# Cross attention of a decoder layer: bias of the values as a product of depth one on TensorE, copy of the values on ScalarE

## The chip, the cores and the metric

The kernel runs on one core of a Trainium2 chip. The metric is the device time of one launch in microseconds. The core has TensorE (PE in the profile, PEld for its weight loads), VectorE (DVE), ScalarE (ACT), GpSimd (POOL) and SyncE (SP), each with its own instruction stream; they wait for each other on semaphores.

## The reference, cut to what matters

A decoder layer on x of 128 sequences of 64 tokens of 128 features (8192 tokens): self attention with 16 heads and a convolution over the heads, cross attention with one head on a context of the same shape, a mixture of eight experts of which each token takes two, each followed by a residual sum and a layernorm. The part around the change is the cross attention:

```python
Q = jnp.einsum('bsd,de->bse', query, Wq) + bq
K = jnp.einsum('bsd,de->bse', key, Wk) + bk
V = jnp.einsum('bsd,de->bse', value, Wv) + bv
scores = jnp.einsum('bqe,bke->bqk', Q, K) * scale
attn = jax.nn.softmax(scores, axis=-1)
return jnp.einsum('bqk,bkv->bqv', attn, V)
```

All is float32; the biases of the cross attention are not zero.

## The kernel before, in words

The program has five blocks one after the other: constants (`prepare`), self attention, cross attention, experts, and the last sum with its layernorm. An engine enters a block when all have left the one before.

The cross attention works on 16 units of 4 tiles (512 tokens). Every engine runs a `body(i, p)` for the iterations i = 0 to 20, in which each step works on another unit (`stage(i, lag, UNITS)` gives unit i - lag, or nothing outside 0 to 15; p is the parity of the buffers). Iterations 0 to 7 are written out, the others up to 15 are a loop over pairs, and the rest is written out again. In iteration i:

- TensorE: scores of unit i-2 (L932), transposes of the weights of i-3 (L941), transposes of x and of the context of unit i (L894, L902), product for the queries of i-1 (L908), output products of i-3 (L955), ranks for the router of i-5 (L983 to L989), products for the keys (L913) and the values (L919) of i-1, transposes of the normalised rows of i-4 (L964) and their router products (L973, eight columns each).
- ScalarE: copy of the transposed weights (L1082), exponent (L1077), copies of the two transposes (L1060, L1065), queries and keys with their biases (L1070, L1073), two copies into the rows for the experts (L1093), the root of the layernorm of i-3 (L1040, L1042), copy of the transpose for the router (`copy_x2T`, L1087), the layernorm itself (`layernorm_apply`, L1049, four instructions), a copy of it (L1055), and the fetch of x for the transposes of unit i+1 (`fetch_x1`, L1034).
- VectorE: ordering of the router's scores, subtraction of the largest score, router arithmetic, the residual sum of i-3 (L1170) and its moments, places of the rows (L1256), the factor of the layernorm (`bias_of_line`, L1191), the bias of the values of i-1 (`bias_v`, L1144), the softmax's sum and division (L1158 to L1163), and last the copy of the router's scores of i-4 (`copy_gate`, L1195).
- GpSimd: eight indirect DMAs per unit (L872) that scatter the rows of unit i-5, behind a small instruction (L869) that waits for the places.

Every engine works through its stream in order, so an instruction that waits holds all that stands behind it. Three waits close the ring from one iteration to the next: the scores (L932) wait for `copy_gate` of the iteration before, since both results lie in one PSUM bank; the x transposes (L894) wait for `fetch_x1`, the last step of ScalarE's body; and the residual sum (L1170) waits for the output products (L955). The values lie in one PSUM bank (`ps_v`), so the next unit's value products wait until they have been read.

Of the kernel before, what the change touches and what calls it, by code (L numbers as in the profile page):

```python
# [11 lines left out]
ALU = mybir.AluOpType  # L12
# [570 lines left out]
def prepare(nc, ps, consts, dram):  # L583

    with ExitStack() as ctx:
# [65 lines left out]
        @block.gpsimd  # L651
        def _(pool):
            nc.gpsimd.memset(consts["ident"][:], 0.0).then_inc(zero, 1)
            nc.gpsimd.memset(consts["mhalf"][:], -0.5)
            nc.gpsimd.memset(consts["eps"][:], EPS)
            nc.gpsimd.memset(consts["ones_b"][:], 1.0).then_inc(zero, 1)

            nc.gpsimd.iota(places[:], pattern=[[TOP, T], [1, TOP]], base=0, channel_multiplier=TOP * T)
            nc.gpsimd.iota(counts[:], pattern=[[1, NT]], base=0, channel_multiplier=0).then_inc(zero, 1)
            pool.wait_ge(zero, 3)  # L660
            nc.gpsimd.affine_select(out=consts["ident"][:], in_=consts["ident"][:], compare_op=ALU.not_equal,
                                    fill=1.0, base=0, pattern=[[-1, P]], channel_multiplier=1
                                    ).then_inc(identity_made, 1)

            nc.gpsimd.affine_select(out=consts["below_b"][:], in_=consts["ones_b"][:], compare_op=ALU.is_gt,
                                    fill=0.0, base=0, pattern=[[1, P]], channel_multiplier=-1)
# [35 lines left out]
def cross_attention(nc, ps, consts, dram, x_all, rows, carried, tile_row, tile_weights, w_all):  # L702
# [11 lines left out]
    with ExitStack() as ctx:  # L714
# [171 lines left out]
        def _(pe):  # L886
# [23 lines left out]
            def kv_products(u, p):  # L910
                pe.wait_ge(cT_sb, u + 1)
                need(pe, k_sb, u)
                nc.tensor.matmul(ps_k, consts["xwk"][:], cT[p][:], start=True, stop=True).then_inc(k_mm, 1)  # L913
                need(pe, v_sb, u)
                for r in range(PR):
                    for b in range(BT):
                        for h in range(2):
                            c = (2 * r + h) * P + b * S
                            last = nc.tensor.matmul(ps_v[64 * h:64 * h + 64, (BT * r + b) * D:(BT * r + b + 1) * D],  # L919
                                                    cT[p][:, c:c + S], consts["xwv"][:], start=True, stop=True)  # L920
                last.then_inc(v_mm, 1)

            def scores(w, p):
# [106 lines left out]
        def _(act):  # L1030
# [36 lines left out]
            def copy_qk(u, p):  # L1067
# [4 lines left out]
                act.wait_ge(k_mm, u + 1)  # L1072
                nc.scalar.activation(kT[p][:], ps_k, ACT.Identity, bias=consts["xbk"][:]).then_inc(k_sb, 1)  # L1073

            def exponent(w, p):
                act.wait_ge(sub_done, w + 1)
                nc.scalar.activation(probs[p][:], probs[p][:], ACT.Exp).then_inc(exp_done, 1)  # L1077
# [22 lines left out]
            def body(i, p):  # L1100
# [12 lines left out]
                    fill_rows(w, 1 - p)  # L1113
                if (w := stage(i, 3, UNITS)) is not None:
                    root(w, 1 - p)
                if (w := stage(i, 4, UNITS)) is not None:
                    copy_x2T(w)
                if (w := stage(i, 3, UNITS)) is not None:
# [14 lines left out]
        def _(dve):  # L1133
# [3 lines left out]

            from_choice, absolute_from_choice = (
                bass.AP(of, 0, [[TG * (E + 1), P], [E + 1, TG], [1, TOP], [1, E]]) for of in (ordered, absolute))

            def bias_v(u, p):
                dve.wait_ge(v_mm, u + 1)
                need(dve, o_mm, u - 1)
                nc.vector.tensor_tensor(v[p][:].rearrange("p r b e -> p (r b) e"),  # L1144
                                        ps_v.rearrange("p (n e) -> p n e", e=D),
                                        consts["xbv"].unsqueeze(1).to_broadcast([P, TG, D]),
                                        ALU.add).then_inc(v_sb, 1)

            def subtract_top(w, p):
                dve.wait_ge(s_mm, w + 1)  # L1150
# [107 lines left out]
            def body(i, p):  # L1258
                if (w := stage(i, 5, UNITS)) is not None:
                    order_scores(w)  # L1260
                if (w := stage(i, 2, UNITS)) is not None:
                    subtract_top(w, p)
                if (w := stage(i, 5, UNITS)) is not None:
                    near_scores(w)
                    count_rows(w)
                if (w := stage(i, 3, UNITS)) is not None:
                    layernorm_stats(w, 1 - p)
                    moments_out(w, 1 - p)
                if (w := stage(i, 5, UNITS)) is not None:
                    mixer_weights(w, 1 - p)  # L1270
                    row_places(w, 1 - p)
                if (w := stage(i, 3, UNITS)) is not None:
                    bias_of_line(w, 1 - p)
                if (u := stage(i, 1, UNITS)) is not None:
                    bias_v(u, 1 - p)
                if (w := stage(i, 2, UNITS)) is not None:
                    normalise(w, p)
                if (w := stage(i, 4, UNITS)) is not None:
                    copy_gate(w)
# [342 lines left out]
def decoder(nc, dram):  # L1622
    with ExitStack() as ctx:
        def tile(name, shape, dt=F32):
# [9 lines left out]
                  "bk": [P, 1], "xbk": [P, 1], "cb": [P, H], "cw": [P, H, KS], "cwb": [P, H], "wqT": [P, P], "wkT": [P, P],  # L1634
                  "wvT": [P, P], "woT": [P, P], "mhalf": [P, 4], "eps": [P, 4],
                  "xwq": [P, P], "xwk": [P, P], "xwv": [P, P], "gateT": [P, E],
                  "ones_b": [P, P], "below_b": [P, P], "tokens": [P, T, TOP], "numbers": [P, NT],
                  "experts": [P, E], "upto": [P, E, E]}
        consts = {n: tile("c_" + n, shape, BF16 if n.endswith("_b") else F32)[:] for n, shape in shapes.items()}
        consts["ready"] = ctx.enter_context(nc.semaphore("constants_ready"))  # L1640
# [30 lines left out]
```

## Time and profile before

| | |
|---|---|
| median of 3 runs | 1173.74 us (1172.59 to 1173.8) |
| profiled execution | 1174.37 us, of it 1172.6 us span |
| mean granted TensorE clock | 0.93 of full |
| cross attention | about 503 to 732 us of the span |
| busy shares: PE, PEld, DVE, ACT, POOL | 87%, 65%, 72%, 65%, 48% |

The shares are those of all five blocks together. What one step of the cross attention is worth is read from the timeline of its iterations, where a row gives the start in us, the time it took, engine, line, operation and tiles, how many instructions were merged into it, and in brackets the idle time of its engine before it and what ended that.

### The profile page before, as it was taken

The numbers are of one execution on the slowest core, as the hardware profiler recorded it, in microseconds if no ns is written. First come the engines' busy times: TensorE is split into PE (matmuls) and PEld (weight loads), VectorE is DVE, ScalarE is ACT, GpSimd is POOL, SyncE is SP. The second block draws the span as 40 slices with busy tenths as digits, with TensorE's granted clock in tenths as the row PEclk, the third lists the DMA queues.
The fourth block names the chain that finished last, engine by engine and source line by source line (L and its number), as shares of the span: only waits on it lengthen the run. The fifth ranks groups of instructions, "written<-read, shape, count | busy, mean of one in ns | idle before, by whom it ended". The sixth has DMA issues, their size and how long they took to land. (4 is left out here: it accounts for less than half of the span.)

```text
span 1172.6 us, 29528 instructions
## 1 busy us (share of the span) xinstructions
PE 1024.0 (87%) x9223; PEld 765.4 (65%) x9223; DVE 841.5 (72%) x2225; ACT 760.2 (65%) x1432; POOL 563.8 (48%) x769
## 2 busy tenths in 40 slices
PE   2799999999999999768787844999999999999965
PEld 1355555555555555545555534999999999999921
DVE  2799999999999999426777775565656566666547
ACT  2688888888888888456766554555555555555526
POOL 2545555555555555002666676244444444444434
PEclk9799999999999999878787757899999999999988
DMA  2000000000000000042333111111111111111167
GB/s 49 10 11 10 10 10 9 9 9 9 9 9 9 9 0 1 1 135 69 92 120 99 49 51 62 47 51 46 47 46 47 45 49 45 46 47 45 35 191 242
DMA packets 70808, 55.11 MB, mean 47 GB/s; under 512 B 11206, under 2 KB 63568, under 8 KB 70752
## 3 DMA queue, kind: packets, MB, share of 16 engines
q1 hardware_dynamic: 50560, 33.13, 10.1%
q0 software_dynamic: 8416, 16.93, 4.3%
q10 hardware_dynamic: 11776, 4.36, 1.4%
q8 instruction: 28, 0.46, 0.2%
q14 instruction: 28, 0.23, 0.1%
HBM read 32.68 MB, written 22.16 MB: 47 GB/s over the span
## 5 line engine op out<-in xcount | busy, mean ns | idle before, releaser
L495 DVE SCALAR_TENSOR_TENSOR near<-ps,c_cw,near 128x512 f32<-128x512 f32 x256 | 177.3, 743 | 21.8 <-ACT near L403 21.8
L1479 DVE TENSOR_TENSOR f_hidden<-ps,f_silu 128x512 f32<-128x512 f32 x135 | 93.4, 692 | 130.1 <-ACT f_silu L1454 112.9
L1386 POOL DMA_INDIRECT results<-f_y,f_place x135 | 134.9, 999 | 33.6 <-POOL f_gate L1384 19.9
L1449 ACT COPY f_w<-w_all 128x512 f32 x135 | 83.5, 619 | 98.4 <-PE ps L1424 97.4
L271 PE MATMUL ps<-near,qT 128*64 128x512 f32 x512 | 138.1, 618 | 10.5 <-DVE near L503 10.5
L872 POOL DMA_INDIRECT rows<-row,to x128 | 124.3, 971 | 42.2 <-issue 40.7
L1410 PE MATMUL ps<-f_xT,f_w 128*128 128x128 f32 x1080 | 144.2, 277 | 0.0
L1415 PE MATMUL ps<-f_xT,f_w 128*128 128x128 f32 x1080 | 143.5, 276 | 0.0
L1424 PE MATMUL ps<-f_w,f_hidden 128*128 128x128 f32 x1080 | 142.7, 275 | 0.0
L177 POOL TENSOR_TENSOR near<-kpad,c_cw 128x1024 f32<-128x1024 f32 x64 | 121.9, 1926 | 28.8 <-ACT kpad L384 28.8
L1410 PEld LDWEIGHTS ps<-f_xT,f_w 128*128 128x128 f32 x1080 | 133.1, 194 | 0.0
L1415 PEld LDWEIGHTS ps<-f_xT,f_w 128*128 128x128 f32 x1080 | 132.3, 193 | 0.0
L1424 PEld LDWEIGHTS ps<-f_w,f_hidden 128*128 128x128 f32 x1080 | 131.2, 192 | 0.1
L1384 POOL TENSOR_TENSOR f_gate<-f_nought 1x1 f32<-1x1 f32 x135 | 24.9, 185 | 192.1 <-DVE f_y L1486 192.0
L1472 DVE COPY f_w<-w_all 128x1024 f32 x135 | 94.8, 702 | 31.4 <-issue 28.7
L271 PE MATMUL ps<-far,qT 128*64 128x384 f32 x512 | 105.2, 489 | 0.0
L403 ACT ACTIVATE near<-kpad,c_cwb,c_cw 128x512 f32<-128x512 f32 x128 | 97.4, 808 | 2.3
L1454 ACT ACTIVATE f_silu<-ps 128x512 f32<-128x512 f32 x135 | 80.6, 597 | 23.5 <-PE ps L1410 22.7
L416 ACT ACTIVATE probs<-probs 128x1024 f32<-128x1024 f32 x64 | 67.5, 1054 | 43.7 <-DVE probs L517 41.5
L421 ACT COPY probsT<-ps 128x512 f32<-128x512 f32 x128 | 73.7, 576 | 26.9 <-PE ps L283 26.8
L517 DVE TENSOR_TENSOR probs<-ps,shift 128x1024 f32<-128x1024 f32 x64 | 78.3, 1223 | 14.0 <-POOL shift L197 12.8
L294 PEld LDWEIGHTS ps<-vbd,probsT 128*64 128x64 f32 x2048 | 71.4, 140 | 22.3 <-issue 20.8
(208 smaller groups left out, 1902.1 us busy)
## 6 DMA issues: line engine op xcount, KB each, us to landing
f_row<-rows SPq DMA_DIRECT2D x135, 65.0 KB, 1.8
c_parts<-results SPq DMA_DIRECT2D x16, 512.0 KB, 5.1
w_natural<-in_L_ffn_w SPq DMA_DIRECT2D x24, 256.0 KB
x_in<-in_x SPq DMA_DIRECT2D x16, 256.0 KB, 2.8
ctx_in<-in_ctx SPq DMA_DIRECT2D x16, 256.0 KB, 3.2
out<-c_done ACTq DMA_DIRECT2D x16, 256.0 KB, 4.9
results<-f_y,f_place POOLq DMA_INDIRECT x135, 2.3
rows<-row,to POOLq DMA_INDIRECT x128
```

The lines of the kernel that those rows point to most:

```text
L177: return nc.gpsimd.tensor_tensor(to[half][:, :, j:j + 2, :], kpad[p][:, :, t:t + S].unsqueeze(2).to_broadcast([P, NB, 2, S]), consts["cw"] ...
L271: last = nc.tensor.matmul(ps_s[s][64 * b:64 * b + 64, 0:columns], qT[p][:, (BT * s + b) * S:(BT * s + b + 1) * S], keys[half][:, BT * s + ...
L403: nc.scalar.activation(near[half][:, :, j, :], kpad[p][:, :, 0:S], ACT.Identity, bias=consts["cwb"][:, o:o + 1], scale=consts["cw"][:, o, ...
L495: nc.vector.scalar_tensor_tensor(out=near[half][:, :, j, :], in0=ps_k, scalar=consts["cw"][:, o, 1:2], in1=near[half][:, :, j, :], op0=ALU ...
L872: pool.indirect_dma_start(rows, bass.IndirectOffsetOnAxis(to[p][:, t, n:n + 1], 0), row[p][:, t, n, :], None).then_inc(scattered[p], 16)
L1386: pool.indirect_dma_start(results, bass.IndirectOffsetOnAxis(place[s][:, 0:1], 0), y[s][:], None, bounds_check=last_place, oob_is_err=Fals ...
L1410: last = nc.tensor.matmul(ps_1[p][:, cols], w13[p][:, 0, cols], xT[p][:], start=True, stop=True)
L1415: last = nc.tensor.matmul(ps_3[p][:, cols], w13[p][:, 1, cols], xT[p][:], start=True, stop=True)
L1424: last = nc.tensor.matmul(ps_y[p], hidden[p][:, cols], w2[p][:, cols], start=(f == 0), stop=(f == FC - 1))
L1449: nc.scalar.copy(w2[p][:], w_all[:, bass.ds(at + 2 * F, F)]).then_inc(w2_copied, 1)
L1472: nc.vector.tensor_copy(w13[p][:].rearrange("p m f -> p (m f)"), w_all[:, bass.ds(at, 2 * F)]).then_inc(w13_copied, 1)
L1479: nc.vector.tensor_tensor(hidden[p][:], ps_3[p], silu[p][:], ALU.mult).then_inc(hidden_done, 1)
```

## The change

`bias_v` goes from VectorE's stream. In its place TensorE writes the bias into the bank of the values ahead of the value products: one product of depth one, a row of ones (128 columns) against the row of the bias, repeated four times (512 columns), and the value products add to it (`start=False`). ScalarE gets `copy_v`, which copies the bank into the tile of the values; it stands behind the root and ahead of the copy of the transpose for the router. A constant of ones in float32 is made in `prepare`.

```diff
+            nc.gpsimd.memset(consts["ones_f"][:], 1.0)
             nc.gpsimd.memset(consts["ones_b"][:], 1.0).then_inc(zero, 1)
...
                 need(pe, v_sb, u)
+                nc.tensor.matmul(ps_v, consts["ones_f"][0:1, :], consts["xbv"][0:1, :].unsqueeze(1).to_broadcast([1, TG, D]),
+                                 start=True, stop=False, skip_group_check=True)
                 for r in range(PR):
                     for b in range(BT):
                         for h in range(2):
                             c = (2 * r + h) * P + b * S
                             last = nc.tensor.matmul(ps_v[64 * h:64 * h + 64, (BT * r + b) * D:(BT * r + b + 1) * D],
-                                                    cT[p][:, c:c + S], consts["xwv"][:], start=True, stop=True)
+                                                    cT[p][:, c:c + S], consts["xwv"][:], start=False, stop=True,
+                                                    skip_group_check=True)
...
+            def copy_v(u, p):
+                act.wait_ge(v_mm, u + 1)
+                need(act, o_mm, u - 1)
+                nc.scalar.copy(v[p][:].rearrange("p r b e -> p (r b e)"), ps_v).then_inc(v_sb, 1)
...
                 if (w := stage(i, 3, UNITS)) is not None:
                     root(w, 1 - p)
+                if (u := stage(i, 1, UNITS)) is not None:
+                    copy_v(u, 1 - p)
                 if (w := stage(i, 4, UNITS)) is not None:
                     copy_x2T(w)
...
-            def bias_v(u, p):
-                dve.wait_ge(v_mm, u + 1)
-                need(dve, o_mm, u - 1)
-                nc.vector.tensor_tensor(v[p][:].rearrange("p r b e -> p (r b) e"),
-                                        ps_v.rearrange("p (n e) -> p n e", e=D),
-                                        consts["xbv"].unsqueeze(1).to_broadcast([P, TG, D]),
-                                        ALU.add).then_inc(v_sb, 1)
...
-                if (u := stage(i, 1, UNITS)) is not None:
-                    bias_v(u, 1 - p)
```

TensorE, iteration 5, from the output products to the router products. Before (`xv` are the values, `ctxT` the transposed context, `x2T` the transpose for the router):

```order
L955 MATMUL ps<-xv,xprobsT 64x128 x8
L983 MATMUL ps<-carried_b,c_ones_b 128x32
L986 MATMUL ps<-both_b,c_ones_b 128x24
L986 MATMUL ps<-both_b,c_ones_b 128x16
L986 MATMUL ps<-both_b,c_ones_b 128x8
L989 MATMUL ps<-both_b,c_below_b 128x32
L913 MATMUL ps<-ctxT,c_xwk 128x512
L919 MATMUL ps<-c_xwv,ctxT 64x128 x8
L964 MATMUL ps<-c_ident,x_1 128x128 x4
L973 MATMUL ps<-c_gateT,x2T 128x8 x4
```

And now:

```order
L959 MATMUL ps<-xv,xprobsT 64x128 x8
L987 MATMUL ps<-carried_b,c_ones_b 128x32
L990 MATMUL ps<-both_b,c_ones_b 128x24
L990 MATMUL ps<-both_b,c_ones_b 128x16
L990 MATMUL ps<-both_b,c_ones_b 128x8
L993 MATMUL ps<-both_b,c_below_b 128x32
L914 MATMUL ps<-ctxT,c_xwk 128x512
L916 MATMUL ps<-c_xbv,c_ones_f 128x512
L922 MATMUL ps<-c_xwv,ctxT 64x128 x8
L968 MATMUL ps<-c_ident,x_1 128x128 x4
L977 MATMUL ps<-c_gateT,x2T 128x8 x4
```

One product of 512 columns stands between the keys' and the values', ahead of the transposes and the router's products; nothing ahead of the output products has moved.

ScalarE, iteration 5, from the keys to the fetch. Before:

```order
L1073 ACTIVATE xkT<-ps,c_xbk 128x512
L1093 COPY row<-x_all 128x4x128 x2
L1040 ACTIVATE xlog<-xveps 128x4
L1042 ACTIVATE xrstd<-xlog 128x4
L1087 COPY x2T<-ps 128x512
L1049 ACTIVATE x_0<-xres,xbias,xrstd 128x128 x4
L1055 COPY x_all<-x_0 128x512
L1034 COPY x_0<-x_all 128x512
```

And now:

```order
L1077 ACTIVATE xkT<-ps,c_xbk 128x512
L1102 COPY row<-x_all 128x4x128 x2
L1044 ACTIVATE xlog<-xveps 128x4
L1046 ACTIVATE xrstd<-xlog 128x4
L1082 COPY xv<-ps 128x512
L1096 COPY x2T<-ps 128x512
L1053 ACTIVATE x_0<-xres,xbias,xrstd 128x128 x4
L1059 COPY x_all<-x_0 128x512
L1038 COPY x_0<-x_all 128x512
```

The copy of the values stands ahead of the layernorm and the fetch; in iterations 1 and 2 it stands directly between the keys and the fetch, since the steps between them have no unit yet.

VectorE, iteration 5, from the places to the copy of the router's scores. Before:

```order
L1256 TENSOR_TENSOR to<-region,offset 128x8
L1191 TENSOR_TENSOR xbias<-xminus,xrstd 128x4
L1144 TENSOR_TENSOR xv<-ps,c_xbv 128x512
L1158 TENSOR_REDUCE xtotal<-xprobs 128x4
L1160 RECIPROCAL xinverse<-xtotal 128x4
L1163 TENSOR_TENSOR xweights<-xprobs,xinverse 128x256
L1195 COPY gates<-ps 128x32
```

And now:

```order
L1259 TENSOR_TENSOR to<-region,offset 128x8
L1194 TENSOR_TENSOR xbias<-xminus,xrstd 128x4
L1161 TENSOR_REDUCE xtotal<-xprobs 128x4
L1163 RECIPROCAL xinverse<-xtotal 128x4
L1166 TENSOR_TENSOR xweights<-xprobs,xinverse 128x256
L1198 COPY gates<-ps 128x32
```

The one instruction of 512 columns between the factor of the layernorm and the softmax's sum is gone.

## Rows read from the trace of the kernel before

**Rows 1.** The page, busy time, share of the span and number of instructions of each engine.

```profile
PE 1024.0 (87%) x9223; PEld 765.4 (65%) x9223; DVE 841.5 (72%) x2225; ACT 760.2 (65%) x1432; POOL 563.8 (48%) x769
```

**Rows 2.** Windows: length, busy PE, PEld, DVE, ACT, POOL, then granted clock, DMA share, GB/s.

```profile
549.11:665.54 116.43, 92.59 (x790) 64.85 (x790) 88.26 (x501) 80.29 (x181) 79.61 (x91) 0.79 0.30 92
594.81:607.28 12.47, 10.06 (x79) 6.86 (x79) 8.79 (x51) 7.90 (x19) 7.85 (x10) 0.75 0.21 64
607.28:618.55 11.27, 8.84 (x79) 6.27 (x79) 8.86 (x51) 8.13 (x19) 7.97 (x10) 0.83 0.45 140
```

**Rows 3.** Timeline of iteration 13 and the start of 14, all engines.

```profile
636.45 1.10 PE L913 MATMUL ps<-ctxT,c_xwk 128*128 128x512 f32 x2
...
636.56 0.69 DVE L1170 TENSOR_TENSOR xres<-ps,x_all 128x512 f32<-128x512 f32 x1 [1.18 <-PE ps L955]
...
637.48 1.09 PE L919 MATMUL ps<-c_xwv,ctxT 128*64 128x128 f32 x16
...
638.51 0.66 PE L964 MATMUL ps<-c_ident,x 128*128 128x128 f32 x4
...
639.55 0.57 ACT L1087 COPY x2T<-ps 128x512 f32<-128x512 f32 x1
...
640.17 1.06 PE L973 MATMUL ps<-c_gateT,x2T 128*128 128x8 f32 x8 [1.01 <-ACT x2T L1087]
...
640.73 0.69 DVE L1144 TENSOR_TENSOR xv<-ps,c_xbv 128x512 f32<-128x512 f32 x1
640.74 1.65 ACT L1049 ACTIVATE x<-xres,xbias,xrstd 128x128 f32<-128x128 f32 x4 [0.62 <-DVE xbias L1191]
...
642.33 0.18 DVE L1195 COPY gates<-ps 128x32 f32<-128x32 f32 x1
...
642.57 1.12 PE L932 MATMUL ps<-xkT,xqT 128*64 128x64 f32 x16 [1.34 <-DVE gates L1195]
...
643.04 0.61 ACT L1034 COPY x<-x_all 128x512 f32 x1
...
644.10 1.06 PE L894 MATMUL ps<-c_ident,x 128*128 128x128 f32 x4
...
644.65 0.42 ACT L1077 ACTIVATE xprobs<-xprobs 128x256 f32<-128x256 f32 x1
...
645.20 0.59 ACT L1060 COPY x1T<-ps 128x512 f32<-128x512 f32 x1
...
647.58 0.69 DVE L1170 TENSOR_TENSOR xres<-ps,x_all 128x512 f32<-128x512 f32 x1 [0.69 <-PE ps L955]
```

**Rows 4.** Timeline, iteration 1, TensorE and ScalarE.

```profile
513.18 1.09 PE L919 MATMUL ps<-c_xwv,ctxT 128*64 128x128 f32 x16
...
513.88 0.61 ACT L1034 COPY x<-x_all 128x512 f32<-128x512 f32 x1
```

**Rows 5.** Timeline, iteration 3, TensorE and ScalarE.

```profile
524.12 1.09 PE L919 MATMUL ps<-c_xwv,ctxT 128*64 128x128 f32 x16
...
526.24 1.65 ACT L1049 ACTIVATE x<-xres,xbias,xrstd 128x128 f32<-128x128 f32 x4 [0.23 <-DVE xbias L1191]
```

**Rows 6.** Timeline, iteration 4, TensorE and ScalarE.

```profile
535.29 0.66 PE L964 MATMUL ps<-c_ident,x 128*128 128x128 f32 x4
...
536.07 0.57 ACT L1087 COPY x2T<-ps 128x512 f32<-128x512 f32 x1
...
536.53 1.65 ACT L1049 ACTIVATE x<-xres,xbias,xrstd 128x128 f32<-128x128 f32 x4
```

**Rows 7.** Timeline, GpSimd's scatter of a late unit.

```profile
685.75 0.18 POOL L869 TENSOR_TENSOR xgate<-xnought 1x1 f32<-1x1 f32 x1
```

**Rows 8.** Timeline, first transposes of the constants.

```profile
5.73 1.08 PE L695 MATMUL ps<-c_ident,attn_natural 128*128 128x128 f32 x4 [5.73 <-DMA gate_natural<-in_L_ffn_gate_w]
```

**Rows 9.** Windows: end of iteration 4's products to the next scores, and after.

```profile
535.95:538.20 2.25, 1.06 (x8) 0.99 (x9) 1.84 (x7) 2.22 (x6) 0.00 (x0) 1.00 0.00 0
539.80:541.00 1.20, 1.20 (x8) 1.20 (x7) 1.00 (x6) 0.69 (x2) 0.00 (x0) 0.50 0.00 0
```

More of the change, by code:

```diff
@@ L1636, in decoder @@
                   "xwq": [P, P], "xwk": [P, P], "xwv": [P, P], "gateT": [P, E],
-                  "ones_b": [P, P], "below_b": [P, P], "tokens": [P, T, TOP], "numbers": [P, NT],
+                  "ones_b": [P, P], "ones_f": [P, P], "below_b": [P, P], "tokens": [P, T, TOP], "numbers": [P, NT],
                   "experts": [P, E], "upto": [P, E, E]}
```

## The prediction

> **What bounds the kernel now.** I began with the page: TensorE is busy for 87% of the span, no other engine above 72% [rows 1]. That is a mean over five blocks, and only the cross attention changes, so I read the granted clock and the busy time of its iterations by windows. From one copy of the router's scores to the tenth after it 116.43 us pass, 11.64 an iteration; TensorE is busy 80% of that, VectorE 76%, ScalarE 69%, at a mean clock of 0.79 [rows 2]. No engine is full, so a chain of waits closes from one iteration to the next. I followed it in the timeline of iteration 13, starting at the residual sum, 636.56 [rows 3]:
>
> - VectorE has router work and the factor of the layernorm (it ends at 640.70: at 640.74 ScalarE's layernorm starts, released by it after 0.62 us idle). Then come `bias_v` (640.73, 0.69 us), the softmax, and the copy of the router's scores at 642.33. The scores start at 642.57; TensorE had been idle 1.34 us for them.
> - ScalarE has the layernorm (640.74), its copy, and the fetch of x, 643.04 to 643.65.
> - TensorE's x transposes need both, the scores ahead of them in its stream and the fetched x. They run at 644.10. The copy of their result (645.20) has a second condition, the exponent ahead of it, which ends at 645.07 and hangs on VectorE. From that copy to the next residual sum it is 2.38 us.
>
> So two chains run side by side from the factor of the layernorm, and `bias_v` is in one of them. ScalarE's is ready at 643.65, 0.45 us before the transposes ran. A second thing in these rows is the clock. A long iteration of 12.47 us shows a mean clock of 0.75, a short one of 11.27 shows 0.83 [rows 2]; 0.5 is the level of 1.2 GHz, 1.0 that of 2.4.
>
> **The change, part by part.**
>
> *Removed:* one sum of 0.69 us per iteration on VectorE. The copy of the router's scores could come at 641.64 instead of 642.33 [rows 3].
>
> *Added on TensorE:* a product of 512 columns in float32. The nearest row is the keys' product, also 512 columns: it starts at 636.45 and the value products follow at 637.48, so 1.03 us at full clock [rows 3]. No row shows a depth of one. Bounds: half of it if only one of the two passes that the row counts were needed, 0.52; twice if it falls at the low level, 2.06. I take 1.03, since everything but the depth is the same. The Trainium skill states the same for small depths (TensorE: Matmul & The Clock Gate, section Why this matters for your kernels: a single product of small K takes as long as one of full K); no row of this trace shows it.
>
> *Added on ScalarE:* a copy of 128x512 from PSUM, 0.57 to 0.59 us by the two copies [rows 3].
>
> *In a steady iteration* the value products end at 637.48 + 1.09 + 1.03 = 639.60, and 0.06 later ScalarE starts the copy, at 639.66; it had just become free (639.55 plus the wait's latency). The router's transposes end at 638.51 + 0.66 + 1.03 = 640.20, so their copy starts at 640.26 instead of 639.55. The layernorm follows such a copy after 0.46 us [rows 6], so at 640.72: just ahead of the 640.74 that VectorE allows. The new work on ScalarE is hidden by the 0.62 us that it waited, with nothing left over: whatever the product costs above 1.03 goes into the fetch one for one. The router's products start 0.62 after the copy, at 640.88, end at 641.94, and the copy of the scores follows at 642.00. That is 0.33 earlier than before, not 0.69, since it now waits for TensorE. Scores and x transposes go to 642.24 and 643.77, against a fetch ready at 643.65. So 0.3 us is gained where the scores run at low clock, as here. Where they run at full clock the fetch decides already and nothing is gained. I count 5 iterations of the first kind: -1.5 us. Iterations 5 to 7, whose layernorm is allowed earlier, lose some 0.1 each: +0.3.
>
> *The first iterations* have not this cover. In iteration 1 the value products ended at 514.27 and the fetch started at 513.88, behind the keys [rows 4]. Now `copy_v` stands ahead of it: it starts at 514.27 + 1.03 + 0.06 = 515.36, ends at 515.94, and the fetch starts there, +2.06. I put the x transposes at +1.9, since TensorE's own stream held them a little beyond the fetch before. Iteration 2 has the same order, but what followed it waited for a softmax behind `bias_v`, which is gone; I estimate +0.3, between nothing and the 1.03 of its product. In iteration 3 the copy starts at 524.12 + 1.09 + 1.03 + 0.06 = 526.30 and the layernorm 0.58 later, against 526.24 [rows 5]: +0.6. In iteration 4 it starts at 535.29 + 0.07 + 1.09 = 536.45 (the transposes overlap the value products' end by 0.07), the next copy waits for the transposes until 537.04, the layernorm starts at 537.50 against 536.53 [rows 6]: +1.0. Sum: +3.8, with iterations 5 to 7 +4.1.
>
> *The last iterations* cost nothing. Iteration 16 delays the layernorm, but the block ends with GpSimd's scatter, which at 685.75 begins with no idle ahead of it [rows 7]; if that cover failed it would be 0.6. *The constant* is a fill on GpSimd next to DMAs that TensorE waits for until 5.73 [rows 8]: nothing, at most 0.2.
>
> *The clock.* Before, the dense products end at 639.17 and begin again at 642.57; in these 3.40 us there are only router products of eight columns [rows 3]. Now it is 640.20 to 642.24, 2.04 us. With full clock throughout, the period would be: to the router's copy 5.44 (642.00 - 636.56), to the end of the exponent 2.74 (645.07 - 642.33), 0.04 to the copy, 2.38 to the next sum: 10.60 instead of 11.64, -1.04 an iteration. How often does the clock now hold? Iteration 4 of before is a sample: its stretch from the transposes to the next scores is only 2.25 us, 1.06 of it busy, at full clock; and by 539.8 the clock is at half all the same [rows 9]. So a short stretch alone does not save it. But long iterations of 12.47 should become rare, and in some the drop should not come. I take half of the possible gain, 0.5 in each of 11 iterations: -5.5, which includes the 1.5 above.
>
> The Trainium skill speaks for more (same page and section: gaps between bursts of matmuls make the clock fall, and short ones don't). By that rule the shortened stretch keeps the clock up, which is the second case below; by rows 9 it needn't.
>
> **Sum.** +4.1 - 5.5 = -1.4 on the profiled 1174.37, 1173.0. That execution was 0.6 above the median of 1173.74, so 1172.3 as a median.
>
> **The rivals.**
>
> 1. *The forecast:* start-up cost and clock gain nearly cancel. Own range 1170.5 to 1175.5. Chance 0.43.
> 2. *The clock stays up* in nearly all iterations: 4.1 - 11 x 1.04 = -7.3, so 1166.4. For it: the light stretch shrinks by 1.4 us. Against it: rows 9. Chance 0.25.
> 3. *Slower: the start-up isn't paid back.* Place: iterations 1 to 4, where the layernorm or the fetch waits behind `copy_v` on ScalarE, and with it all TensorE work. Price +4.1. If the clock keeps its pattern only the 1.5 comes back: +2.6, 1176.3; at a product of 1.3 us instead of 1.03, another 0.27 in 12 iterations, 1179.5. It decides as soon as the 11 steady iterations give back less than about 0.15 each. Chance 0.27.
> 4. *VectorE's chain alone counts:* the full 0.69 in 11 iterations and no start-up cost, -7.6, 1166.1. Against it: the fetch ends only 0.45 before the transposes, and the router's products come later. Chance 0.05.
>
> **How the numbers follow.** A measurement here can tell 0.2%, 2.35 us. Of the first case 0.34 lies within that, 0.07 below and 0.02 above; the second and fourth are faster; of the third 0.02 is within it. Faster 0.37, same 0.36, slower 0.27. The range runs from just above the second case to between the two figures of the third: 1167 to 1178, with about 0.1 left out on either side. The bound of a dearer product (2.06) would go beyond it, the cheap one (0.52) would take some 1.5 us from the first iterations and stays in.
>
> **What would show it.** After the change: the product and its follower 1.03 us apart; x transposes of iteration 2 some 1.9 us later after the block's start, those of iteration 5 some 3.8; layernorm within 0.1 of its factor from iteration 8 on; VectorE idle some 0.3 us for the router's products ahead of its copy; steady period about 11.1 us with a mean clock near 0.85 to 0.9. The prediction is wrong if the product costs more, if the clock holds throughout or not at all, or if the copy makes the fetch late in the steady iterations.

## The result and the profile after

| | before | after |
|---|---|---|
| median | 1173.16 us (4 runs) | 1163.37 us (4 runs, 1161.77 to 1164.47) |
| ratio | | 0.9917, 95% interval 0.9903 to 0.9932 |
| span of the profiled execution | 1172.6 us | 1160.0 us |
| clock, residual sum of iteration 5 to that of 16 | 0.79 in 127.55 us | 0.95 in 112.02 us |

Faster by 0.83%, and outside the range on record (1167 to 1178). The two profiled executions lie further apart than the medians, 12.6 us against 9.8, since that of before was slower than its median and that of the changed kernel faster: what follows on single parts is read from this pair. The page of the changed kernel, its first rows (PEclk is the granted clock of 40 equal slices in tenths):

```profile
span 1160.0 us, 29589 instructions
...
PE 1022.6 (88%) x9255; PEld 757.2 (65%) x9255; DVE 831.9 (72%) x2209; ACT 768.9 (66%) x1448; POOL 565.3 (49%) x770
...
PEclk9899999999999999869999957999999999999988
```

Against [rows 1] TensorE executes 32 more rows (two for each of 16 products) and yet is busy 1.4 us less: its other matmuls run faster. The page's shares tell no more. The windows of the changed kernel do (length, busy time of the engines, granted clock, DMA share, GB/s): iterations 5 to 16, then one iteration whose clock held and one whose clock fell.

```profile
545.15:657.17 112.02, 97.14 (x889) 61.46 (x887) 90.46 (x539) 91.69 (x207) 83.12 (x95) 0.95 0.34 106
576.11:585.97 9.86, 8.29 (x82) 5.13 (x81) 8.21 (x50) 8.46 (x19) 7.55 (x9) 1.00 0.27 83
558.00:568.90 10.90, 9.85 (x84) 6.83 (x81) 8.22 (x52) 8.65 (x20) 8.59 (x10) 0.84 0.43 124
```

An iteration takes 112.02 / 11 = 10.18 us, where before it took 127.55 / 11 = 11.60. Eight of the eleven ran at a clock of 1.00, in 9.61 to 10.26 us (9.90 in the mean); the other three showed 0.84 and took 10.9 to 11.0. Before, none of the eleven was above 0.85. Now the timeline of the iteration that holds, which answers to [rows 3]:

```profile
576.11 0.69 DVE L1173 TENSOR_TENSOR xres<-ps,x_all 128x512 f32<-128x512 f32 x1 [0.15 <-issue]
...
576.80 1.12 PE L916 MATMUL ps<-c_xbv,c_ones_f 1*128 1x512 f32 x2
...
577.85 1.09 PE L922 MATMUL ps<-c_xwv,ctxT 128*64 128x128 f32 x16
...
578.99 0.59 ACT L1082 COPY xv<-ps 128x512 f32<-128x512 f32 x1
...
579.57 0.59 ACT L1096 COPY x2T<-ps 128x512 f32<-128x512 f32 x1
...
580.06 0.16 DVE L1194 TENSOR_TENSOR xbias<-xminus,xrstd 128x4 f32<-128x4 f32 x1
580.21 0.97 PEld L977 LDWEIGHTS ps<-c_gateT,x2T 128*128 128x128 f32 x8 [0.91 <-ACT x2T L1096]
580.21 1.06 PE L977 MATMUL ps<-c_gateT,x2T 128*128 128x8 f32 x8 [0.67 <-ACT x2T L1096]
580.26 1.65 ACT L1053 ACTIVATE x<-xres,xbias,xrstd 128x128 f32<-128x128 f32 x4
...
581.47 0.18 DVE L1198 COPY gates<-ps 128x32 f32<-128x32 f32 x1
...
581.80 0.69 PE L936 MATMUL ps<-xkT,xqT 128*64 128x64 f32 x16 [0.53 <-DVE gates L1198]
...
583.22 0.66 PE L895 MATMUL ps<-c_ident,x 128*128 128x128 f32 x4 [0.37 <-ACT x L1038]
...
583.71 0.60 PE L903 MATMUL ps<-c_ident,ctx_in 128*128 128x128 f32 x4
...
583.98 0.57 ACT L1064 COPY x1T<-ps 128x512 f32<-128x512 f32 x1
...
585.97 0.69 DVE L1173 TENSOR_TENSOR xres<-ps,x_all 128x512 f32<-128x512 f32 x1 [0.16 <-PE ps L959]
```

The product and its follower are 1.05 us apart, the copy of the values takes 0.59, and the layernorm starts 0.04 after its factor: all as costed. What differs is on the right-hand side of the iteration: the scores take 0.69 us, where they took 1.12 in [rows 3], the x transposes 0.66 instead of 1.06, those of the context 0.60 instead of 0.88. The x transposes are now released by the fetch. The row of the context transposes before was this one:

```profile
644.96 0.88 PE L902 MATMUL ps<-c_ident,ctx_in 128*128 128x128 f32 x4
```

The places where the clock fell in the changed kernel look like this one (TensorE):

```profile
590.29 1.06 PE L977 MATMUL ps<-c_gateT,x2T 128*128 128x8 f32 x8 [0.68 <-ACT x2T L1096]
591.63 1.12 PE L936 MATMUL ps<-xkT,xqT 128*64 128x64 f32 x16 [0.28 <-DVE gates L1198]
592.68 0.69 PE L945 MATMUL ps<-c_ident,xweights 128*128 128x128 f32 x2
593.22 1.11 PE L895 MATMUL ps<-c_ident,x 128*128 128x128 f32 x4
```

Such rows come at four of the twelve scores between 549 and 664 us; before, the scores or the transposes behind them were slow in every iteration. Among the waits two rows fell most. The kernel before, 543.66 to 671.21 (us in total, times, longest):

```profile
DVE xres L1170 <- PE ps L955: 16.6, 12, 2.2
PE ps L932 <- DVE gates L1195: 14.8, 11, 1.8
```

The changed kernel, 545.15 to 657.17:

```profile
ACT xkT L1077 <- PE ps L914: 12.0, 11, 1.2
...
PE ps L936 <- DVE gates L1198: 3.9, 11, 0.5
DVE xres L1173 <- PE ps L959: 3.6, 6, 0.9
DVE gates L1198 <- PE ps L977: 3.2, 9, 0.6
```

GpSimd closes the picture. Its timeline from one unit of the scatter to the next:

```profile
590.82 0.37 POOL L870 TENSOR_TENSOR xgate<-xnought 1x1 f32<-1x1 f32 x1
591.35 0.99 POOL L873 DMA_INDIRECT rows<-row,to  x1 [0.15 <-issue]
592.64 0.96 POOL L873 DMA_INDIRECT rows<-row,to  x1 [0.30 <-issue]
...
600.23 0.96 POOL L873 DMA_INDIRECT rows<-row,to  x1 [0.30 <-issue]
601.21 0.18 POOL L870 TENSOR_TENSOR xgate<-xnought 1x1 f32<-1x1 f32 x1
```

Eight DMAs at 0.96 + 0.30 us and the small instruction make some 10.2 us, and the next unit begins at once, as it does for every unit behind the first. The sixteen starts run from 549.13 to 706.63, 10.5 apart in the mean; before they ran from 547.63 to 718.36, 11.4 apart. So from the first scatter on GpSimd sets the end of the block, and the ring of the other engines, whose iterations at full clock take 9.90 us in the mean, would be ready sooner.

### The profile page after: what moved, and what is told of

Its sections match the earlier page's. It is cut to its first block and busy times, and to the rows that moved or that the text cites. A ratio compares the mean times of both kernels' runs of the same rounds, so it can differ in the third digit from the quotient of the medians.

```text
span 1160.0 us, 29589 instructions
## 1 busy us (share of the span) xinstructions
PE 1022.6 (88%) x9255; PEld 757.2 (65%) x9255; DVE 831.9 (72%) x2209; ACT 768.9 (66%) x1448; POOL 565.3 (49%) x770
## 3 DMA queue, kind: packets, MB, share of 16 engines
q1 hardware_dynamic: 50560, 33.13, 10.2%
## 5 line engine op out<-in xcount | busy, mean ns | idle before, releaser
L271 PE MATMUL ps<-near,qT 128*64 128x512 f32 x512 | 137.7, 616 | 10.4 <-DVE near L503 10.2
```

The source lines that it names most:

```text
L271: last = nc.tensor.matmul(ps_s[s][64 * b:64 * b + 64, 0:columns], qT[p][:, (BT * s + b) * S:(BT * s + b + 1) * S], keys[half][:, BT * s + ...
```

## The experiments

The first question was which part of the change makes it faster.

**e1_product_only.** The product stays, but its result is overwritten; VectorE keeps its sum and ScalarE gets no copy.

```diff
                 need(pe, v_sb, u)
+                nc.tensor.matmul(ps_v, consts["ones_f"][0:1, :], consts["xbv"][0:1, :].unsqueeze(1).to_broadcast([1, TG, D]),
+                                 start=True, stop=True, skip_group_check=True)
```

> The kernel before, with only TensorE's part: the product of depth one runs ahead of the value products in every unit, but they overwrite it, and VectorE still adds the bias. Theory A (the clock is what was won, and TensorE's extra work in the thin stretch of the iteration is half of the reason): the stretch with only router products shrinks from 3.4 to about 2.4 us, the granted clock in iterations 5 to 16 rises from 0.79 to about 0.87, and the time falls by 1 to 4 us in spite of a start-up cost of about 2. Theory B (only the shorter chain on VectorE was won, the product merely costs): the clock stays at 0.79 and the time rises by 2 to 4 us.

Measured 1163.44 us, ratio 0.9914 (0.9893 to 0.9935), as fast as the whole change. Its window from iteration 5 to 16:

```profile
544.85:661.23 116.38, 98.93 (x889) 62.07 (x886) 97.04 (x550) 85.46 (x196) 82.97 (x96) 0.94 0.32 101
```

A product whose result nobody reads gives the whole gain, more than the 1 to 4 us that theory A had given it.

**e2_no_product.** The change without the product; the values lack their bias.

```diff
-                nc.tensor.matmul(ps_v, consts["ones_f"][0:1, :], ...
-                                                    cT[p][:, c:c + S], consts["xwv"][:], start=False, stop=True,
+                                                    cT[p][:, c:c + S], consts["xwv"][:], start=True, stop=True,
```

> The changed kernel without its product of depth one: ScalarE copies the values, the bias of the values is left out of the result. Theory A: the stretch with only router products is about 3 us, the clock in iterations 5 to 16 falls back to 0.80 to 0.88 from 0.95, and the time is 2 to 6 us above the changed kernel's 1163.4, although TensorE has a microsecond less to do in each iteration. Theory B: faster than the changed kernel by 1 to 3 us, since the start-up gets shorter by the product.

1170.45 us, 0.9983 (0.9970 to 0.9995), clock 0.80 from iteration 5 to 16. Taking work off VectorE, which is what the edit seems to be about, is worth 0.2%. Without its product the changed kernel is 7 us slower, although TensorE has less to do.

**e3_copy_last.** `copy_v` behind the fetch of x, as the last step of ScalarE's body.

```diff
-                if (u := stage(i, 1, UNITS)) is not None:
-                    copy_v(u, 1 - p)
...
                     fetch_x1(u, 1 - p)
+                if (u := stage(i, 1, UNITS)) is not None:
+                    copy_v(u, 1 - p)
```

> The changed kernel with the copy of the values as the last step of ScalarE's body, behind the fetch. The start-up delay of the first iterations (2.1 us up to the residual sum of iteration 5) should go, and the router's copy comes 0.6 us earlier. If GpSimd's scatter is the bound of iterations 5 to 20 (10.2 us a unit), only the start-up is won: 2 to 2.5 us below the changed kernel, about 1161. If the ring of TensorE and ScalarE is the bound, another 0.1 an iteration, about 1159.5. If the earlier router products leave a thinner stretch again and the clock falls more often, it comes out slower than the changed kernel.

1161.79 us, 0.9903 (0.9886 to 0.9920), not to be told from the changed kernel. The fetch of the first iterations did come earlier, but the residual sum of iteration 5 stood at 545.25, against 545.15: the query product of iteration 4 took 1.91 us here at the low level, 1.02 in the changed kernel.

**e6_bias_later.** The kernel before with only the order of two steps on VectorE changed: `bias_v` behind `copy_gate`.

```diff
-                if (u := stage(i, 1, UNITS)) is not None:
-                    bias_v(u, 1 - p)
...
                     copy_gate(w)
+                if (u := stage(i, 1, UNITS)) is not None:
+                    bias_v(u, 1 - p)
```

> The kernel before, in which only VectorE's bias sum moves behind the copy of the router's scores; no product of depth one, no copy on ScalarE. The scores come about 0.7 us earlier, VectorE's work is the same. Theory A: the thin stretch is 2.7 us instead of 3.4, the clock rises only in part (0.82 to 0.9), 2 to 6 us faster than before. Theory B: the whole gain of the change or more, 10 to 12 us faster than before, since the start-up delay is not there.

1166.89 us, 0.9951 (0.9934 to 0.9968), clock 0.82. So VectorE's part of the ring was worth something, if taken off without the 0.6 us on ScalarE: more than in e2.

**e4_pool_after and e5_pool_before.** Two fills of 128x512 and two drains per unit on GpSimd, in the changed kernel and in that of before.

```diff
                 nc.gpsimd.tensor_tensor(gate_p[0:1, :], nought[0:1, :], nought[0:1, :], ALU.add).then_inc(opened, 1)
+                for _ in range(2):
+                    nc.gpsimd.memset(idle[:], 0.0)
+                    pool.drain()
```

> The changed kernel with some 1 us of idle fills added to GpSimd ahead of each unit's scatter (two fills of 512 columns, 16 units). If GpSimd's scatter, which follows itself without idle time in this kernel, is the bound of the cross attention, the whole addition is seen: 14 to 18 us slower than the changed kernel. If the ring of TensorE, VectorE and ScalarE is the bound, 0 to 4 us.

> The kernel before with the same addition on GpSimd. There GpSimd waited 0.7 to 2 us for VectorE in most iterations, and only the last four units follow each other without idle time: 4 to 7 us slower than before if that reading is right, 16 if GpSimd was the bound already.

1206.28 us (1.0285, 1.0268 to 1.0302) and 1203.78 (1.0267, 1.0250 to 1.0285). The timeline of GpSimd in e4:

```profile
603.15 0.18 POOL L871 TENSOR_TENSOR xgate<-xnought 1x1 f32<-1x1 f32 x1
603.28 0.51 POOL L873 MEMSET xidle<- 128x512 f32 x1
604.88 0.52 POOL L873 MEMSET xidle<- 128x512 f32 x1 [1.09 <-issue]
606.20 0.99 POOL L877 DMA_INDIRECT rows<-row,to  x1 [0.79 <-issue]
```

The first DMA starts 3.05 us behind the small instruction, and up to 4.96 in other units; without the fills it was 0.34 to 0.53 behind the first unit. The load was meant as 1 us a unit and was nearly three: from the first to the last scatter 200.5 us pass instead of 157.5, 43 in 15 units. Both forecasts, which counted on 1 us, were far too low. The changed kernel became 1206.3 - 1163.4 = 43 slower, all of it; the kernel before 31. The missing 12 are about the room that GpSimd had before, where its starts were 11.4 apart instead of 10.5. When GpSimd bounds both, the change is worth nothing (it is 2.5 us behind, and its first scatter starts 3.45 later, at 548.72 instead of 545.27).

The second question: why does a discarded product keep the clock up? Three kernels put it elsewhere, one made it shorter.

**e7_fill_gap.** Between the transposes for the router and the router's products, into the bank of the queries, from iteration 4 on.

```diff
                 last.then_inc(x2t_mm, 1)
+                pe.wait_ge(q_sb, upto(w + 4, UNITS))
+                nc.tensor.matmul(ps_q, consts["ones_f"][0:1, :], consts["xbv"][0:1, :].unsqueeze(1).to_broadcast([1, TG, D]),
+                                 start=True, stop=True, skip_group_check=True)
```

> The kernel before with a product of depth one and 512 columns whose result nobody reads, placed in TensorE's idle time between the transposes of the normalised rows and the router's products, from iteration 4 on. VectorE keeps the bias sum, the value products have nothing ahead of them. Theory A (work in the thin stretch keeps the granted clock up): clock in iterations 5 to 16 at 0.93 or more, no start-up cost, 10 to 13 us faster than before. Theory B (an order or a wait changed by the product ahead of the value products is what won): no faster than before, or slower by up to 1 us.

1173.35 us, 1.0004 (0.9995 to 1.0014). From the residual sum of iteration 5 to that of 16 TensorE was busy 112.00 us of 127.07, and the clock was 0.79 all the same.

**e8_product_quarter.** As e1 with 128 columns instead of 512 (`ps_v[:, 0:128]`).

> The kernel before with a discarded product of depth one of 128 instead of 512 columns ahead of the value products. Theory A: a quarter of the work fills the thin stretch less, the clock in iterations 5 to 16 lies between 0.79 and the 0.94 of the whole product, and the time falls by 1 to 4 us. If the time falls by nearly the same 9 us as with the whole product, it is not the amount of TensorE work but its place or a wait that matters.

1171.42 us, 0.9987 (0.9971 to 1.0002), single runs from 1165.9 to 1175.1; clock 0.80 in the profiled one. The result is no faster than before, and too scattered to tell the theories apart.

**e9_behind_values and e10_ahead_scores.** The lines of e7 behind the value products (`last.then_inc(v_mm, 1)`), and behind the router's products (`last.then_inc(gate_mm, 1)`).

> The kernel before, with the discarded product of 512 columns behind the value products and ahead of the transposes for the router (bank of the queries). The values are no longer delayed, the router's transposes are, as in the kernel with the product ahead of the values. Theory A, the dense stretch ahead of the thin one counts (a product joined to it keeps the clock up, one behind it does not): as with the product ahead of the values, 1162 to 1166 us, clock 0.93 to 0.95 in iterations 5 to 16. Theory B, the idle time in one piece counts (1.35 us ahead of the scores in the kernel before and with the product in the gap, 0.62 where it stood ahead of the values): the router's products come 1 us later and the copy of the scores with them, so the piece ahead of the scores is short here too, 1162 to 1166. Theory C, what held the clock was the later arrival of the values themselves on VectorE: no gain, 1171 to 1174.

> The kernel before, with the discarded product behind the router's products, where TensorE waited 1.35 us for the copy of the router's scores. It hides in that wait as long as it takes less. Left over are 1.01 us of idle ahead of the router's products and some 0.3 ahead of the scores. Theory B (longest idle in one piece ahead of the scores): the clock holds, 1162 to 1167 us, clock 0.90 to 0.95 in iterations 5 to 16. Theory A (length of the dense stretch ahead of the thin one): nothing is joined to it, so the clock falls as before, 0.79 to 0.82, 1170 to 1174.

1177.87 us (1.0049, 1.0032 to 1.0066) and 1174.21 (1.0021, 1.0011 to 1.0031), clock 0.79 in both. Theories A and B fall: in e9 the idle pieces ahead of the router's products and of the scores were those of e1 (0.67 or 0.68, and 0.38, in iteration 5 of both), and in e10 the idle ahead of the scores was nearly filled. Theory C, which forecast no gain, missed e9 by 4 us.

**e11_both and e12_gap_and_later.** The edit of e6 together with that of e1, and with that of e7.

> The kernel before, with the discarded product ahead of the value products and the sum of the bias moved behind the copy of the router's scores on VectorE: two edits, each of which alone made it faster (1163.4 and 1166.9). If the ring of TensorE, VectorE and ScalarE set the time their gains would add to about 1157. If GpSimd's scatter (10.2 us a unit with no idle) is what is left, only an earlier first scatter counts, and the time is 1160 to 1163.

> The kernel before, with the discarded product in the gap ahead of the router's products and the sum of the bias moved behind the copy of the router's scores. The one long idle piece ahead of the scores (1.35 us) shrinks by up to 0.69 to about 0.65. Theory B (the longest idle in one piece counts): the clock holds in nearly all iterations, 1160 to 1164 us, clock 0.93 or more. Theory A (only work joined to the dense stretch counts): no better than the move of the sum alone, 1166 to 1168, clock about 0.82.

1165.51 us (0.9937, 0.9914 to 0.9959) and 1167.67 (0.9958, 0.9946 to 0.9971). e11 misses both figures. The clock was 0.96, but an iteration took 117.19 / 11 = 10.65 us, no less than in e1 (10.58): two iterations in which the clock fell took 11.9 and 11.3, and those at 1.00 took 10.3 to 10.7, longer than the 9.90 of the changed kernel. Also, from the residual sum of iteration 16 to the next 14.40 us passed, against 12.00 in e1: there the router's products took 1.88 us, at the low level. Why the iterations at full clock are longer was not followed. In e12 the product did nothing that e6 had not done.

**e13_product_first, e14_product_loop.** e1 with a condition around its product: in iterations 1 to 7 alone (`isinstance(u, int) and u < 7`), and in all others alone.

> The kernel before, with the discarded product ahead of the value products in iterations 1 to 7 only. Theory S, each steady iteration decides by its own stream: the clock holds in iterations 5 to 7 and then falls as before; 1168 to 1172 us. Theory H, what the first iterations set is kept by the later ones (an iteration whose clock held leads to one that holds): 1163 to 1166 us.

> The kernel before, with the discarded product ahead of the value products from iteration 8 on only. Theory S: the clock holds from iteration 8 on; 1164 to 1168 us. Theory H: the pattern of before, set in iterations 4 to 7, goes on and the product only costs; 1172 to 1176 us.

1170.56 us (0.9982, 0.9973 to 0.9992) and 1163.26 (0.9919, 0.9903 to 0.9936). Without the product from iteration 8 on, e13 falls back to clocks of 0.71 to 0.85; with it from there on, e14 still falls in iteration 8 and then runs seven iterations at 1.00, a little faster than theory S said. Nothing is handed on from the first ones: the stream of the steady iterations decides.

**e15_before_shift, e16_after_shift.** Both kernels with a late start of the block.

```diff
+            for _ in range(9):
+                nc.scalar.copy(idle[:], x_all[:, 0:TG, :])
+                act.drain()
             fetch_x1(0, 0)
```

> The kernel before, with nine copies of 128x512 on ScalarE ahead of the block's first fetch: the whole block starts some 5.5 us later, and nothing in it is changed. Theories S and H: 5.5 us slower, 1177 to 1179, clock 0.79 in iterations 5 to 16. Theory M, the moment at which the work falls decides whether the clock drops: the difference to before is something else than 5.5, by more than 2 us either way.

> The changed kernel with the same nine copies ahead of the block's first fetch. Theories S and H: 5.5 us slower than the changed kernel, 1168 to 1170 (ratio to before 0.996 to 0.998), clock 0.95 in iterations 5 to 16. Theory M: another difference than 5.5, by more than 2 us; as a whole slower than 1172 if the clock falls as often as before.

1178.07 us (1.0045) and 1168.19 (0.9963), clocks 0.79 and 0.95: they moved by 5.5 and 4.8 us, where the copies were to cost 5.5. The moment is not the cause.

**e17_full_behind_values, e18_full_in_gap.** The places of e9 and e7, where depth one had not helped, with the same 512 columns and all 128 rows.

```diff
                 last.then_inc(x2t_mm, 1)
+                pe.wait_ge(q_sb, upto(w + 4, UNITS))
+                nc.tensor.matmul(ps_q, consts["xwk"][:], consts["xwv"][:].unsqueeze(1).to_broadcast([P, TG, D]),
+                                 start=True, stop=True, skip_group_check=True)
```

> The kernel before, with a discarded product of 512 columns and depth 128 (two weight matrices as operands) behind the value products, where the one of depth one gave 1177.9 us and a clock of about 0.8. Theory K, a product of depth one does not count as activity for the clock: with 128 rows in the same place the clock holds as in the kernel with the product ahead of the values, 0.93 or more in iterations 5 to 16, and the time is 1162 to 1167 us. Theory L, the place counts and not the depth: 1176 to 1179, clock near 0.8.

> The kernel before, with the same discarded product of depth 128 in the gap ahead of the router's products, where the one of depth one left every interval as it was (1173.4 us, clock 0.79). Theory K: the clock holds in most iterations, 1162 to 1168 us, clock 0.9 or more. Theory L: 1172 to 1175 and 0.79 as with depth one.

1161.36 us (0.9918, 0.9900 to 0.9936) and **1157.22** (0.9885, 0.9863 to 0.9906). Both are a little faster than theory K said. Here are e7 and e18 side by side, first TensorE's timeline with depth one:

```profile
588.75 0.65 PE L965 MATMUL ps<-c_ident,x 128*128 128x128 f32 x4
589.34 1.12 PE L968 MATMUL ps<-c_xbv,c_ones_f 1*128 1x512 f32 x2
590.42 1.06 PE L977 MATMUL ps<-c_gateT,x2T 128*128 128x8 f32 x8
592.82 1.12 PE L933 MATMUL ps<-xkT,xqT 128*64 128x64 f32 x16 [1.35 <-DVE gates L1199]
```

With depth 128, in the same place and the same iteration:

```profile
583.39 0.66 PE L964 MATMUL ps<-c_ident,x 128*128 128x128 f32 x4
583.89 1.02 PE L967 MATMUL ps<-c_xwv,c_xwk 128*128 128x512 f32 x2
585.06 1.06 PE L976 MATMUL ps<-c_gateT,x2T 128*128 128x8 f32 x8 [0.15 <-ACT x2T L1090]
587.48 0.69 PE L932 MATMUL ps<-xkT,xqT 128*64 128x64 f32 x16 [1.36 <-DVE gates L1198]
```

The columns, the time on TensorE (to within 0.1 us) and the idle ahead of the scores agree; the scores take 1.12 us in one and 0.69 in the other. Their windows, iterations 5 to 16 (e7, then e18):

```profile
541.75:668.82 127.07, 112.00 (x888) 73.61 (x886) 97.22 (x551) 86.49 (x196) 84.28 (x97) 0.79 0.30 93
```

```profile
541.43:652.97 111.54, 91.27 (x887) 56.95 (x885) 95.94 (x551) 84.08 (x196) 82.84 (x95) 1.00 0.34 106
```

And those of the place behind the values (e9, then e17):

```profile
546.42:674.71 128.29, 113.60 (x888) 73.98 (x886) 97.16 (x551) 87.14 (x195) 84.45 (x97) 0.79 0.29 91
```

```profile
543.40:657.41 114.01, 95.21 (x888) 60.83 (x886) 96.51 (x550) 85.51 (x195) 83.03 (x96) 0.96 0.34 102
```

e18 computes all of the reference with the bias where it was, and beats the changed kernel by 6 us in the medians (by 4 in the ratios, whose intervals just touch): it does without the later first iterations (first scatter at 545.40 instead of 549.13), and in the profiled execution none of its eleven iterations falls.

## Why the prediction was wrong

**The costs of the parts: right.** Product 1.05 us (1.03 taken), copy 0.59, layernorm 0.04 behind its factor, VectorE waiting 0.36 us in the mean for the router's products (3.2 us in 9 waits; some 0.3 said). The bound of 0.52 for half the passes is out. The Trainium skill says that a single product of small depth, 32 in its example, takes as long as one of full depth (TensorE: Matmul & The Clock Gate, section Why this matters for your kernels); the trace agrees for a depth of one, 1.05 against 1.03.

**"With full clock throughout, the period would be 10.60": wrong, by 0.74.** This sum was put together from [rows 3], where part of the iteration ran at the low level. Its terms at full clock, in the timeline above: residual sum to router's copy 5.36 (taken 5.44); router's copy to the copy of xT 581.47 to 583.98, 2.51 (2.74 + 0.04; the scores in it had taken 1.12 instead of 0.69); from there to the next sum 1.99 (2.38; the transposes of the context had taken 0.88 instead of 0.60). Together 9.86, and 9.90 in the mean of the eight iterations at 1.00. I had called a time "at full clock" without looking whether each row in it was. The gain to be had was thus 1.7 us an iteration, not 1.04.

**"I take half of the possible gain": wrong.** This was the step with the most weight: 0.5 us in each of 11 iterations were forecast, and 127.55 - 112.02 = 15.5 us in 11, 1.4 each, were measured. It rested on [rows 9], a short stretch after which the clock fell anyway, in one start-up iteration. Of the twelve scores of the steady part eight ran at full clock. With 1.04 the second rival (clock stays up, 0.25) gave 1166.4; it had the right mechanism and was still too small. And the range on record did not even hold it: it begins at 1167, above the 1166.4 of a case with a chance of 0.25, while its text says that only about 0.1 is left out below.

**The sum of the pair.** Forecast were 1173.0 and measured 1161.8 for the profiled execution, 11.2 less. Of these the steady iterations make 10.0 (15.5 instead of 5.5), the first ones 2.0, and a block that began 0.6 earlier, which the change does not explain, 0.6; the last units gave 1.4 back.

**Start-up, +3.8: too much, by one to two.** The residual sum of iteration 5 came at 545.15, before at 543.66: +1.5, or +2.1 when the block's earlier start (its first copy at 505.40 instead of 506.01) is added. But one trace of each is little here. In before, e5, e14 and e15, which are the same up to there, that sum comes 38.0 to 39.5 us behind the block's first fetch, in the changed kernel, e4 and e16 41.1 to 41.6: +2.6 in the mean. The spread of the first four goes with the clock: the query product of iteration 4 took 1.92 us in before and e14, and 1.02 in e5 and e15, as in the changed kernel. The same holds for iterations 1 and 2. In this pair the x transposes of iteration 2 came 2.4 us later (516.53, before 514.74, and the same 0.61), where 1.9 was said, but the changed kernel's keys in iteration 1 had taken 1.88 us instead of 1.19, at the low level.

**"The last iterations cost nothing ... the block ends with GpSimd's scatter, which begins with no idle ahead of it": right, and not thought through.** The rows of that instruction around [rows 7] show a cap on any gain: where GpSimd follows itself without idle, its units are 10.2 us apart, and when the ring becomes faster than that, GpSimd decides.

```profile
695.95 0.18 POOL L869 TENSOR_TENSOR xgate<-xnought 1x1 f32<-1x1 f32 x1
706.15 0.18 POOL L869 TENSOR_TENSOR xgate<-xnought 1x1 f32<-1x1 f32 x1
```

In the changed kernel the residual sum of iteration 16 comes 14.0 us earlier than before (657.17 against 671.21), the last scatter 11.7 (706.63 against 718.36). e4 and e5 show the cap directly: 43 and 31 us for the same load.

**The cause of the clock's gain, which the prediction named as "the light stretch 3.40 to 2.04": shown in part.** It is TensorE's stream and not VectorE's relief (e1 against e2). It is decided in the steady iterations (e13, e14) and not by the moment (e15, e16). A product of depth one kept the clock up in none of the three other places where it was tried (e7, e9, e10), one of depth 128 did in both of its places (e17, e18).

Why depth one helps just ahead of the value products is argued and not shown. There it pushes these, and the transposes behind them, 1.05 us towards the scores: from the end of the transposes to the scores it is 2.0 to 2.3 us in the changed kernel, 3.0 to 3.8 before, 2.8 to 3.2 in e2. In e7 and e10, if the product is not counted, that stretch is as long as before, and the clock is that of before; in e9 it is 2.1 to 2.8 and the clock falls, but there the product leaves another 1.1 us ahead of the transposes. The length of this stretch does not decide alone: in e14, with the product, it is 2.3 to 2.7 us in iterations 9 to 15, all at a clock of 1.00, and in e6, without it, 2.4 to 2.6 in iterations 9 to 13, at 0.76 to 0.82.

**Open:** What sets e14 and e6 apart. TensorE's idle ahead of the x transposes, behind the scores, was 0.7 to 0.9 us in those iterations of e6 and at most 0.2 in e14, but in e11 it was 0.5 to 0.6 in iterations 10 to 14, all at 1.00, with a stretch of 2.0 to 2.1. No run changed one of the two alone. Whether the four transposes count like other products was not tried either; if they don't, e9 has one stretch where the text above sees two. And e17 and e18 changed the operands' values together with the depth (weight matrices for a row of ones and the bias), so it may be the number of rows or the data in them.

## What to carry to other kernels

Where a loop runs at a granted clock below 1, first sum its period with rows at full clock alone, each checked, and then ask which engine caps it: here 9.86 for the ring and 10.2 for GpSimd. The second could be read in the trace of before; the first needs a full-clock time for the rows that ran at the low level, which other iterations of that trace show. If dense work comes in bursts with thin work between, try a discarded product of full depth in the gap, one line, hidden where TensorE waits anyway; don't count on a product of depth one, which gave nothing in three of four places here. And when a change has three parts, run each alone: this one was built to relieve VectorE, and its gain came from the cost that it added to TensorE.

## What the runs showed of the hardware

- A product 1x128 by 1x512 in float32 takes 1.05 us to the next, like one of depth 128 (1.03), but does not hold the clock: 1.12 us of it in the gap left the granted clock at 0.79, 1.02 us of depth 128 in the same gap brought it to 1.00.
- The records call TensorE busy 112.00 of 127.07 us in e7 (88%) at a clock of 0.79, and 91.27 of 111.54 in e18 (82%) at 1.00. The busy share of the profile does not tell which clock is granted.
- In every iteration from 5 to 15 of before the granted clock was 0.85 or less, though TensorE's longest wait was 1.8 us (the row of the scores above). The Trainium skill (TensorE: Matmul & The Clock Gate, section Why this matters for your kernels) ties the fall to gaps between bursts of matmuls; in this trace the clock fell where router products of eight columns stood between two idle pieces, 1.0 us ahead of them and 1.0 to 1.8 behind.
- An indirect DMA of GpSimd holds it for 0.96 us and 0.30 until the next. A fill of 128x512, 0.52 us busy, with a drain behind it, was followed by the next after 1.6 to 3.5 us in e4.
